# Block sums spread over 31 steps, weight casts in 68 pieces, four token buffers, and two-buffer product loads in an attention and feed-forward layer

## The chip, the cores and the metric

One Trainium2 chip; the same program runs on all 8 cores, each on its own data. The time of a run is the device time in microseconds of the slowest core. Core 2b+h computes half h (2048 rows) of batch entry b and needs the keys and values of all 4096 rows of that entry.

## The reference

```
x  = x + LN(h)*gamma + beta,  h = u + attn(u) @ Wo + bo,  u = LN(x)
x  = x + gelu(LN(x) @ w1 + b1) @ w2 + b2
attn: 16 heads of 64, rotary q and k, softmax(q k^T / 8) v
x (4, 4096, 1024) f32; Wqkv (1024, 3072); w1 (1024, 4096); w2 (4096, 1024)
```

## The kernel before

**Stage 0.** The 32 token tiles of x are normalised and transposed to feature-major bf16 (tile lnT, stored as ln_s in eight loads of 512 tokens), and keys, queries and values of the first four heads are projected.

**Attention** runs in 32 blocks of 32 steps (NSTEP = 1024), each block one pair of heads (p) by 512 queries (qi), in the order BLOCKS. A step is two score matmuls (event S, 128 keys), one exponential of 1024 columns on ScalarE into a ring of 8 slots, and the products with the values (event PV). One list SCHED, made by schedule(), orders the events for every engine; each engine walks through it and does its own part, held back only by its semaphore waits. An engine with no wait runs ahead of the steps. Eight steps are a cycle c; a step n has c, t = divmod(n + 5, 8). In t 0 to 5 of most cycles TensorE also does one sixth of an item each: R (keys or queries, with rotation on VectorE, squares on GpSimd and 8 small stores on SyncE), V (values), O (output projection of 128 rows, followed by two norms and a transpose TT), or F (256 hidden columns of the first feed-forward product for 512 rows, copied by VectorE to csn and stored by SyncE to pre_s, event FS). In these cycles all items use one pair of PSUM banks, so VectorE must empty it before the next item starts.

Items by cycle: R of group 1 in c 1 to 12 (loads 8 to 15), R and V of group 2 in c 13 to 40, R of group 3 in c 41 to 52, none in c 53 to 69, then O0 to O3, F0 and so on. Seven F items are left for after the last step.

**The sum of a block** (events B, pieces 0 to 6). Piece 0, some 6 steps after the block's last step: VectorE copies the PSUM result to pvcb (L1354). At lags of 8, 11, 12, 15, 22 and 24 steps after the block: SyncE moves the denominators to den8 (L741), VectorE takes reciprocals (L1359), SyncE stores them to rec_s (L744), waits for that and loads them spread over 64 partitions into recb (L751), VectorE multiplies (L1364, qao<-pvcb,recb), SyncE stores to attn_s (L758). The copy of the next block waits for the multiply of this one.

**Guard.** Before the first block of a group, its score bound negB_t is made from the squares of the last R items (events G and N: small matmuls and reductions, in order on VectorE with the rest). The guard of group 3 (event N at step 442) is needed by block 14, from step 448.

**GpSimd's DMA queue** carries token loads lnT<-ln_s (1 MB, two buffers by ld % 2, L502), weight loads with conversion (L489, L495), and the conversion of wo, w1 and w2 to bf16 in DRAM (cast_weights, L509, L515, L521) in 17 pieces, one at the event Q of each of the blocks 1 to 17: one of 2 MB, sixteen of 1 MB of output. The event W0 (at step 531 in the list) loads wo_s, bo, gamma and beta.

**After the last step** TensorE does the seven F items, then second(q, p): 128 matmuls for 256 output rows each (L998), which wait hidden unit by hidden unit for the Gelu of the stored products; ScalarE (hidden, L1133) reads each product g back from pre_s through four buffers, pre_t[g % 4], two in k_fm and two in csn. The csn buffers are also those of the F items, so products 2 and 3 are asked for only at event PL 2, step NSTEP + 40, and the other ones after that.

Of the kernel before, what the change touches and what calls it, by code (L numbers as in the profile page):

```python
# [9 lines left out]
AF = mybir.ActivationFunctionType  # L10
# [3 lines left out]
S = 4096  # L14
# [18 lines left out]
NSTEP = len(BLOCKS) * KC  # L33
# [27 lines left out]

def later_items():
# [26 lines left out]
ITEMS += LATER  # L89
O_ITEM = [next(i for i, x in enumerate(ITEMS) if x[0] == "O" and x[2] == o) for o in range(16)]  # L90
# [28 lines left out]
def schedule():  # L119

# [55 lines left out]
    for o, n in ((12, -40), (13, -30), (14, -20)):  # L176
        then.setdefault(NSTEP + n, []).extend([("X", o, 0), ("XA", o, 0)])
    for r in range(4):
        then.setdefault(KC * (BLOCKS.index((2 + r, 3)) + 1) + 7, []).append(("W2", r, 0))
    for x, i in enumerate(range(INSIDE, REST)):  # L180
        f = ITEMS[i][2]
        then.setdefault(NSTEP + 8 + 4 * x, []).extend([("I", i, 9), ("WL", f + 2, 0)])
        then.setdefault(NSTEP + 12 + 4 * x, []).append(("FS", f, 0))
    then.setdefault(NSTEP - 4, []).append(("PL", 0, 0))
    then.setdefault(NSTEP + 40, []).append(("PL", 2, 0))
    for n in range(NSTEP + 48):
# [27 lines left out]
        for piece, lag in ((1, 8), (2, 11), (3, 12), (4, 15), (5, 22), (6, 24)):  # L214
            if n - lag >= KC and (n - lag) % KC == 0 and (n - lag) // KC <= len(BLOCKS):
                ev.append(("B", (n - lag) // KC - 1, piece))
# [54 lines left out]
def build_nc():  # L271
# [39 lines left out]
           "wk0", "wk1", "wk2", "wk3", "wv0", "wv1", "ln0", "ln1", "cs0", "cs1",  # L311
# [36 lines left out]
    with (  # L348
# [138 lines left out]
        def _(gpsimd):  # L487
# [12 lines left out]
            def load_tokens(ld):  # L500
                c, k = LOADS[ld][2], ld % 2
                gpsimd.dma_start(  # L502
                    lnT[:, k * 4096:(k + 1) * 4096].rearrange("p (dc u) -> p dc u", u=512),
                    ln1s_r[:, c, :, :]).then_inc(sb.h("ln%d" % k), 16)

            def cast_weights(i):

                if i == 0:
                    gpsimd.dma_start(  # L509
                        wob_s.rearrange("p (cc u) -> p cc u", u=1024),  # L510
                        wo_d.rearrange("(cc p) u -> p cc u", p=128),
                    ).then_inc(sb.h("wc0"), 16)
                elif i < 9:
                    dc = i - 1
                    gpsimd.dma_start(  # L515
                        w1b_s.rearrange("p (h d u) -> p h d u", d=8, u=256)[:, :, dc, :],
                        w1_d[dc * 128:(dc + 1) * 128, :].rearrange("p (h u) -> p h u", u=256),
                    ).then_inc(sb.h("wc1"), 16)
                else:
                    o = (i - 9) * 4  # L520
                    gpsimd.dma_start(  # L521
                        w2b_s[:, o * 1024:(o + 4) * 1024].rearrange(
                            "p (hc u) -> p hc u", u=1024),
                        w2_d[o * 128:(o + 4) * 128, :].rearrange("(hc p) u -> p hc u", p=128),
                    ).then_inc(sb.h("wc2"), 16)
# [26 lines left out]
            for kind, i, k in SCHED:  # L552
                if kind == "Q" and 1 <= i <= 17:
                    cast_weights(i - 1)
                if kind == "W0":
# [7 lines left out]
                    gpsimd.wait_ge(sb.h("wc0"), 16)  # L563
# [9 lines left out]
                if kind == "WL" and i < 48:  # L573
                    if i == 0:
                        gpsimd.wait_ge(sb.h("wc1"), 128)
                    if i >= 2:
                        gpsimd.wait_ge(sb.h("item"), F_ITEM[i - 2] + 1)
                    load_w1(gpsimd, i)
                if kind == "W2":
                    j = BLOCKS.index((2 + i, 3))  # L580
                    if i == 0:
                        gpsimd.wait_ge(sb.h("wc2"), 128)
# [38 lines left out]
                if i == LOAD_END[ld] and 8 <= ld + 2 < len(LOADS):  # L621
                    gpsimd.wait_ge(sb.h("item"), i + 1)
                    if ld == 6:
                        for par in range(2):
                            gpsimd.wait_ge(sb.h("lo%d" % par), 16 * 4)
                    load_tokens(ld + 2)
# [38 lines left out]
        def _(sync):  # L665
# [31 lines left out]
            for kind, i, k in SCHED:  # L697
# [64 lines left out]
                if kind == "PL":  # L762


                    sync.wait_ge(sb.h("item"), F_ITEM[31] + 1)
                    for par in range(2):
                        sync.wait_ge(sb.h("ps%d" % par), 16 * (24 if i == 2 else 16))
                    load_product(i)
                    load_product(i + 1)
# [10 lines left out]
            for g in range(4, 48):  # L780
# [9 lines left out]
                sync.wait_ge(sb.h("gl"), 2 * (g - 4) + 2)  # L790
# [15 lines left out]
        def _(tensor):  # L806
# [26 lines left out]
            for kind, i, k in SCHED:  # L833
# [11 lines left out]
                if kind == "I":  # L845
                    what, ld, arg = ITEMS[i]
                    if i < NBASE:
                        g, vv, c = LOADS[ld]
                        ln = lnT[:, (ld % 2) * 4096:(ld % 2) * 4096 + 4096]
                    if k in (0, 9):  # L850
# [14 lines left out]
                        else:  # L865
                            tensor.wait_ge(sb.h("ln%d" % (ld % 2)), 16 * ((ld - 8) // 2 + 1))
# [183 lines left out]
        def _(scalar):  # L1050
# [430 lines left out]
```

## Time and profile before

| | |
|---|---|
| median of 3 runs | 1785.63 us (1781.85 to 1956.04) |
| profiled execution, device time | 1771.27 us |
| its span on the slowest core | 1769.2 us (cores 1746.5 to 1769.2) |
| mean granted TensorE clock, core 0 | 0.972 |
| busy: TensorE, ScalarE, VectorE, GpSimd | 1576.3, 1265.4, 651.2, 422.2 us |
| DMA: queue of GpSimd, queue of SyncE | 28.4%, 25.4% of 16 engines' span |

A span is the time from a core's first to its last instruction. Blocks are read by the starts of VectorE's copies L1354: between two of them lie 32 steps.

### The profile page before, as it was taken

Reading aid. Unit: us, or ns where it says so; the run is one execution under the profiler, and the core shown is the slowest. Engines: PE = TensorE matmul, PEld = TensorE weight load, DVE = VectorE, ACT = ScalarE, POOL = GpSimd, SP = SyncE. Lnnn points to the kernel's source line nnn. Section 1 sums busy time; section 2 is a strip of 40 time slices with the busy share of each in tenths; the row PEclk is TensorE's granted clock in tenths of the full one; section 3 lists DMA queues with packets and bytes.
Section 4 is the critical chain, followed back from the end, with each engine's and each line's share of the span. In section 5 each row is a group of like instructions: output and inputs, shape, how many; then the busy total and the mean of one; then the engine's idle time right before and its main releaser. Section 6 shows DMA issues by size and latency. Waiting matters only on the chain.

```text
span 1769.2 us, 35583 instructions; the slowest of 8 cores (1746.5 to 1769.2 us)
## 1 busy us (share of the span) xinstructions
PE 1576.3 (89%) x11801; PEld 786.6 (44%) x11844; DVE 651.2 (37%) x913; ACT 1265.4 (72%) x1288; POOL 422.2 (24%) x402
## 2 busy tenths in 40 slices
PE   2998987899999998578888999999999968999997
PEld 1443543455545444223344544555545423444443
DVE  3894654444433565010243155122552121601001
ACT  3464875799989887689999988999989904440220
POOL 0653332212112232100420240002420421123101
PEclk9998998999999999889999999999999999999999
DMA  9968868465444555930122533445645568594412
GB/s 228 296 199 200 167 150 198 80 116 101 107 105 100 135 136 141 115 110 22 55 93 73 167 127 107 125 129 177 209 154 194 176 193 237 184 337 153 143 48 72
DMA packets 126377, 259.06 MB, mean 146 GB/s; under 512 B 28288, under 2 KB 71424, under 8 KB 120960
## 3 DMA queue, kind: packets, MB, share of 16 engines
q0 software_dynamic: 48128, 116.40, 28.4%
q1 hardware_dynamic: 78080, 140.39, 25.4%
q8 instruction: 108, 1.77, 0.4%
q14 instruction: 61, 0.50, 0.1%
HBM read 214.52 MB, written 77.73 MB: 165 GB/s over the span
## 4 chain that ended last, share of the span: by engine, by line
PE 57%; DMA 15%; ACT 9%; DVE 8%; issue 6%; SPq 3%; POOL 1%; DVEq 0%; ACTq 0%; POOLq 0%
PE ps L905 18%; PE ps L972 18%; PE ps L945 9%; ACT ring L1123 7%; PE ps L998 7%; DMA den<-pvcb 3%; PE ps L1042 3%; DMA csn<-pre_s 3%; DMA wbuf<-wv 2%; SPq L724 2%; DMA recb<-rec_s 2%; DMA lnT<-ln_s 1%; DMA k_fm<-pre_s 1%; PE ps L895 1%; PE ps L889 1%
## 5 line engine op out<-in xcount | busy, mean ns | idle before, releaser
L1123 ACT ACTIVATE ring<-ps,negB_t 128x1024 bf16<-128x1024 f32 x1024 | 1096.7, 1115 | 161.1 <-PE ps L945 128.5
L972 PE MATMUL ps<-ring,v_tm 64*65 64x512 bf16 x4096 | 629.8, 381 | 15.3 <-DVE pvcb L1354 14.2
L945 PE MATMUL ps<-qao,k_fm 64*128 64x512 bf16 x2048 | 417.5, 383 | 56.3 <-ACT ring L1123 55.5
L972 PEld LDWEIGHTS ps<-ring,v_tm 64*65 64x65 bf16 x4096 | 247.4, 108 | 238.6 <-issue 115.7
L945 PEld LDWEIGHTS ps<-qao,k_fm 64*128 64x128 bf16 x2048 | 126.0, 95 | 190.2 <-issue 125.2
L905 PE MATMUL ps<-k_fm,wbuf 64*128 64x512 bf16 x1312 | 190.1, 380 | 9.4 <-DVE k_fm L1240 9.4
L1278 DVE COPY csn<-ps 128x1024 f32<-128x1024 f32 x48 | 58.8, 1225 | 260.7 <-PE ps L905 237.4
L605 POOL TENSOR_TENSOR sq_t<-stg 128x512 bf16<-128x512 bf16 x48 | 51.3, 1068 | 329.4 <-DVE stg L1184 327.2
L905 PEld LDWEIGHTS ps<-k_fm,wbuf 64*128 64x128 bf16 x1312 | 76.7, 94 | 77.0 <-issue 43.3
L481 POOL DMA_DIRECT2D wbuf<-w1b_s x48 | 26.2, 545 | 350.3 <-PE ps L905 313.1
L1373 DVE TENSOR_TENSOR pvcb<-ps,pvcb 128x1024 f32<-128x1024 f32 x8 | 9.8, 1224 | 219.5 <-PE ps L998 198.3
L1364 DVE TENSOR_TENSOR qao<-pvcb,recb 64x1024 bf16<-64x1024 f32 x32 | 45.9, 1435 | 111.3 <-DMA recb<-rec_s 111.3
L905 PE MATMUL ps<-k_fm,lnT 64*128 64x512 bf16 x512 | 74.5, 380 | 4.6 <-DVE negB_t L1345 4.6
L1354 DVE COPY pvcb<-ps 65x1024 f32<-65x1024 f32 x32 | 39.0, 1220 | 106.7 <-PE ps L972 106.5
L905 PE MATMUL ps<-lnT,v_tm 64*128 64x512 bf16 x384 | 60.2, 408 | 16.1 <-DMA lnT<-ln_s 11.4
L1171 DVE TENSOR_SCALAR rope_t<-ps,bkq_s 128x512 f32<-128x512 f32 x36 | 27.2, 755 | 116.5 <-PE ps L905 115.8
L905 PE MATMUL ps<-lnT,wbuf 64*128 64x512 bf16 x384 | 59.2, 401 | 7.2 <-DVE rope_t L1172 4.0
L1320 DVE TENSOR_TENSOR v_tm<-ps,bvb_s 128x512 bf16<-128x512 f32 x64 | 41.2, 688 | 54.5 <-PE ps L905 48.4
L895 PE MATMUL ps<-wbuf,lnT 128*128 128x512 bf16 x250 | 58.6, 379 | 2.2 <-DMA wbuf<-wv 1.7
L905 PE MATMUL ps<-lnT,k_fm 64*128 64x512 bf16 x384 | 54.8, 376 | 3.7 <-DVE v_tm L1320 3.7
L611 POOL TENSOR_TENSOR sq_s<-sq_t 128x512 bf16<-128x512 bf16 x48 | 55.3, 1152 | 10.0 <-POOL sq_t L606 9.7
L841 PE MATMUL ps<-ident_b,ring 128*128 128x128 bf16 x256 | 21.2, 230 | 34.0 <-ACT ring L1068 20.9
(166 smaller groups left out, 1728.1 us busy)
## 6 DMA issues: line engine op xcount, KB each, us to landing
lnT<-ln_s POOLq DMA_DIRECT2D x24, 1024.0 KB, 6.8
wbuf<-w1b_s POOLq DMA_DIRECT2D x48, 512.0 KB, 4.8
pre_s<-csn SPq DMA_DIRECT2D x48, 512.0 KB, 5.0
k_fm<-x SPq DMA_DIRECT2D x24, 512.0 KB, 11.2
k_fm<-pre_s SPq DMA_DIRECT2D x24, 512.0 KB, 6.8
csn<-pre_s SPq DMA_DIRECT2D x24, 512.0 KB, 6.1
csn<-csk SPq DMA_DIRECT2D x32, 256.0 KB, 3.9
csn<-snk SPq DMA_DIRECT2D x32, 256.0 KB, 5.2
```

Source lines behind the costliest of these rows:

```text
L605: gpsimd.tensor_mul(sq_t[:, 0:512], e, e).then_inc(sb.h("sqa"), 1)
L611: gpsimd.tensor_add(sq_s[:, (it % 2) * 512:(it % 2) * 512 + 512], sq_t[:, 0:512], sq_t[:, 512:1024]).then_inc(sb.h("sqs"), 1)
L895: last = tensor.matmul(banks(i)[k], lhs, rhs, start=(dc == 0), stop=(dc == NDC - 1))
L905: last = tensor.matmul(banks(i)[y], lhs, rhs, start=(dc == 0 and k == 0), stop=(dc == NDC - 1 and k == 5), tile_position=(half.start, 0))
L945: last = tensor.matmul(ps[:, b:b + 512], k_fm[half, p * S + kc * 128:p * S + kc * 128 + 128], q_t[half, (j % 2) * 512:(j % 2) * 512 + 512] ...
L972: last = tensor.matmul(pv_b[hh][0:65, :], v_tm[half, v0:v0 + 65], ring[half, r0:r0 + 512], start=(kc == 0 and k == 0), stop=(kc == KC - 1 ...
L998: last = tensor.matmul(ps[:, b:b + 512], h1_at(q, hc)[:, tok:tok + 128], w2_at(hc)[:, h * 512:(h + 1) * 512], start=(hc == 0), stop=(hc == ...
L1042: last = tensor.matmul(ps[:, b:b + 512], lhs, rhs, start=(dc == 0), stop=(dc == NDC - 1))
L1123: scalar.activation(ring[:, (n % RING) * 1024:(n % RING) * 1024 + 1024], ps[:, b:b + 1024], AF.Exp, bias=negB_t[:, p:p + 1], scale=0.125). ...
L1278: vector.tensor_copy(csn[:, (arg % 2) * 1024:(arg % 2) * 1024 + 1024], pair(i),).then_inc(sb.h("evac"), 1)
L1320: last = vector.tensor_add(v_r[:, 4 * vv:4 * vv + 4, kc + y, :].rearrange("p pr (h u) -> p pr h u", u=65)[:, :, :, 0:64], b.rearrange("p ( ...
L1364: vector.tensor_tensor(ao_t, pvc[0:64, :], recb[0:64, :], ALU.mult).then_inc(sb.h("ao"), 1)
```

## The change

- Sums: for all blocks but the last of each qi the lags are 8, 14, 15, 19, 29 and 31; for those four blocks they stay (END_LAGS).
- Casts: 68 pieces (4 of wo, 32 of w1, 32 of w2, each 0.25 MB of output, wo 0.5 MB), at new events C: two a cycle in c 13 to 30 (36 pieces, wo and w1), one a cycle in c 53 to 84 (w2).
- Token loads: loads 8 to 15 use four buffers (the two of lnT and two in k_fm); load wv(1) moves from the end of load 10 to that of load 6, wkq(2) from 8 to 9, wkq(3) from 12 to 17.
- O1, O2, O9 and O10 may follow their predecessor by one cycle instead of two. Worked out by the same rule, O0 to O3 stand at cycles 70, 71, 72, 74 (70, 72, 74, 76 before), F0 at 77 (79), O8 to O11 at 110, 111, 112, 114 (110, 112, 114, 116), and five F items are left at the end instead of seven.
- Products: EARLY is 7. Products 0 to 6 go through the two buffers in k_fm while the last F items run, each load behind the store of an F item (event PL x+2 with FS); products from 7 on go through all four.
- Loads and additions of x for O12 to O14 come at steps NSTEP - 90, -74 and -58 instead of -40, -30 and -20.

```diff
-        if o < 12 and first >= done[o // 4] + 38 and c >= last_o + 2:
+        gap = 1 if o in (1, 2, 9, 10) else 2
+        if o < 12 and first >= done[o // 4] + 38 and c >= last_o + gap:
...
+END_LAGS = [(8, 14, 15, 19, 29, 31), (8, 11, 12, 15, 22, 24)]
+LAST_BLOCKS = [max(j for j, b in enumerate(BLOCKS) if b[1] == q) for q in range(4)]
...
+EARLY = 2 + REST - INSIDE
+PRE_BUF = [g % 2 if g < EARLY else (2, 3, EARLY % 2, 1 - EARLY % 2)[(g - EARLY) % 4]
+           for g in range(48)]
...
-        then.setdefault(NSTEP + 12 + 4 * x, []).append(("FS", f, 0))
-    then.setdefault(NSTEP - 4, []).append(("PL", 0, 0))
-    then.setdefault(NSTEP + 40, []).append(("PL", 2, 0))
+        then.setdefault(NSTEP + 12 + 4 * x, []).extend([("FS", f, 0), ("PL", x + 2, 0)])
+    then.setdefault(NSTEP - 4, []).extend([("PL", 0, 0), ("PL", 1, 0)])
...
+        if t in (2, 6) and 13 <= c < 31:
+            ev.append(("C", 2 * (c - 13) + (t == 6), 0))
+        if t == 3 and 53 <= c < 85:
+            ev.append(("C", c - 17, 0))
...
+                gpsimd.wait_ge(sb.h("lo%d" % (c % 2)), 16 * (4 if ld < 10 else c // 2 + 1))
+                if LN_BEFORE[ld] == 7 and LN_BUF[ld] >= 2:
+                    gpsimd.wait_ge(sb.h("nrm"), NT)
+                else:
+                    gpsimd.wait_ge(sb.h("item"), LOAD_END[LN_BEFORE[ld]] + 1)
...
-                if kind == "Q" and 1 <= i <= 17:
-                    cast_weights(i - 1)
+                if kind == "C":
+                    cast_weights(i)
...
-                if i == LOAD_END[8]:
+                if i == LOAD_END[6]:
+                    load_wv(1)
+                if i == LOAD_END[9]:
                     load_wkq(2)
-                if i == LOAD_END[10]:
-                    load_wv(1)
-                if i == LOAD_END[12]:
+                if i == LOAD_END[17]:
                     load_wkq(3)
...
+                if PRE_BEFORE[g] is not None:
+                    sync.wait_ge(sb.h("gl"), 2 * PRE_BEFORE[g] + 2)
+                elif PRE_BUF[g] < 2:
+                    sync.wait_ge(sb.h("item"), F_ITEM[31] + 1)
+                for par in range(2):
+                    if g == 0:
+                        sync.wait_ge(sb.h("ps%d" % par), 16 * 16)
+                    if g == EARLY:
+                        sync.wait_ge(sb.h("ps%d" % par), 16 * 24)
```

## Rows read from the trace of the kernel before

**Rows 1.** The page, part 1: busy time, share, instructions

```profile
PE 1576.3 (89%) x11801; PEld 786.6 (44%) x11844; DVE 651.2 (37%) x913; ACT 1265.4 (72%) x1288; POOL 422.2 (24%) x402
```

**Rows 2.** Windows, exponentials only: length, ACT busy (count), clock, DMA share, GB/s

```profile
208.64:253.99 45.35, 34.57 (x32) 0.96 0.73 152
253.99:308.35 54.36, 34.75 (x33) 0.87 0.83 185
308.35:353.02 44.67, 31.72 (x30) 0.92 0.43 81
353.02:462.16 109.14, 103.98 (x97) 1.00 0.53 101
...
400.00:420.00 20.00, 19.33 (x19) 1.00 0.25 52
...
462.16:539.26 77.10, 69.47 (x65) 1.00 0.53 112
...
575.65:619.89 44.24, 37.48 (x36) 0.96 0.52 135
619.89:660.73 40.84, 34.77 (x33) 0.96 0.58 143
660.73:707.76 47.03, 34.87 (x33) 0.92 0.56 135
707.76:760.12 52.36, 30.39 (x30) 0.79 0.92 146
```

**Rows 3.** Windows, all engines: length; busy of PE, PEld, DVE, ACT, POOL; clock; DMA

```profile
826.39:858.90 32.51, 26.25 (x192) 11.20 (x192) 2.64 (x3) 32.51 (x33) 14.60 (x10) 1.00 0.19 53
...
1157.64:1193.38 35.74, 35.74 (x323) 19.57 (x320) 7.35 (x7) 34.54 (x33) 2.11 (x4) 1.00 0.44 133
...
1416.68:1449.47 32.79, 26.01 (x110) 10.97 (x112) 9.80 (x9) 3.82 (x5) 2.64 (x5) 0.95 0.59 189
1449.47:1492.35 42.88, 29.89 (x129) 12.90 (x130) 1.23 (x2) 18.26 (x28) 12.51 (x9) 0.88 0.81 245
```

**Rows 4.** VectorE in order of time: last rotation, the sums' multiply, idle before

```profile
153.95 0.68 DVE L1315 TENSOR_TENSOR stg<-rope_t 128x512 bf16<-128x512 f32 x1
...
237.15 1.22 DVE L1364 TENSOR_TENSOR qao<-pvcb,recb 64x1024 bf16<-64x1024 f32 x1 [7.74 <-DMA recb<-rec_s]
...
376.01 1.22 DVE L1364 TENSOR_TENSOR qao<-pvcb,recb 64x1024 bf16<-64x1024 f32 x1 [6.37 <-DMA recb<-rec_s]
...
690.71 1.22 DVE L1364 TENSOR_TENSOR qao<-pvcb,recb 64x1024 bf16<-64x1024 f32 x1 [6.09 <-DMA recb<-rec_s]
...
754.69 1.22 DVE L1364 TENSOR_TENSOR qao<-pvcb,recb 64x1024 bf16<-64x1024 f32 x1 [22.04 <-DMA recb<-rec_s]
```

**Rows 5.** ScalarE in order of time: two exponentials after a long wait

```profile
590.23 1.11 ACT L1123 ACTIVATE ring<-ps,negB_t 128x1024 bf16<-128x1024 f32 x1 [4.03 <-PE ps L945]
...
756.30 3.13 ACT L1123 ACTIVATE ring<-ps,negB_t 128x1024 bf16<-128x1024 f32 x3 [17.07 <-DVE negB_t L1345]
```

**Rows 6.** GpSimd in order of time: start of the token loads, burst of casts

```profile
156.52 0.62 POOL L502 DMA_DIRECT2D lnT<-ln_s  x1 [9.04 <-DMA ln_s<-lnT]
...
710.54 2.99 POOL L521 DMA_DIRECT2D w2b_s<-w  x4
```

**Rows 7.** The page, part 6: DMA issue of tokens, KB, median us to landing

```profile
lnT<-ln_s POOLq DMA_DIRECT2D x24, 1024.0 KB, 6.8
```

**Rows 8.** The chain that ended last, in order of time: start, us, what

```profile
268.86 25.29 DMA lnT<-ln_s
...
713.58 17.38 DMA den<-pvcb
731.40 10.90 DMA rec_s<-rec
742.42 12.10 DMA recb<-rec_s
```

**Rows 9.** TensorE in order of time, first pass of the second product

```profile
1465.15 5.16 PE L998 MATMUL ps<-v_tm,ring 128*128 128x512 bf16 x16 [12.06 <-ACT ring L1133]
```

More of the change, by code:

```diff
@@ L59 @@
 NBASE = len(ITEMS)
+LN_BUF = [(ld - 8) % 4 if 8 <= ld < 16 else ld % 2 for ld in range(len(LOADS))]
+LN_TURN = [sum(LN_BUF[x] == LN_BUF[ld] for x in range(8, ld + 1)) for ld in range(len(LOADS))]
+LN_BEFORE = [max((x for x in range(ld) if LN_BUF[x] == LN_BUF[ld]), default=7)
+             for ld in range(len(LOADS))]
 def later_items():
@@ L88 @@
 LATER, CYCLES, INSIDE, REST = later_items()
+END_LAGS = [(8, 14, 15, 19, 29, 31), (8, 11, 12, 15, 22, 24)]
+LAST_BLOCKS = [max(j for j, b in enumerate(BLOCKS) if b[1] == q) for q in range(4)]
 ITEMS += LATER
+EARLY = 2 + REST - INSIDE
+PRE_BUF = [g % 2 if g < EARLY else (2, 3, EARLY % 2, 1 - EARLY % 2)[(g - EARLY) % 4]
+           for g in range(48)]
+PRE_BEFORE = [max((x for x in range(g) if PRE_BUF[x] == PRE_BUF[g]), default=None)
+              for g in range(48)]
+PRE_TURN = [PRE_BUF[:g + 1].count(PRE_BUF[g]) for g in range(48)]
 O_ITEM = [next(i for i, x in enumerate(ITEMS) if x[0] == "O" and x[2] == o) for o in range(16)]
@@ L175, in schedule @@
     then.setdefault(8 * min(CYCLES) - 5 - 24, []).append(("W0", 0, 0))
-    for o, n in ((12, -40), (13, -30), (14, -20)):
+    for o, n in ((12, -90), (13, -74), (14, -58)):
         then.setdefault(NSTEP + n, []).extend([("X", o, 0), ("XA", o, 0)])
@@ L213, in schedule @@
                 ev.append(("B", steps[-1] // KC, 0))
-        for piece, lag in ((1, 8), (2, 11), (3, 12), (4, 15), (5, 22), (6, 24)):
-            if n - lag >= KC and (n - lag) % KC == 0 and (n - lag) // KC <= len(BLOCKS):
-                ev.append(("B", (n - lag) // KC - 1, piece))
+        for j in range(max(0, n // KC - 2), min(n // KC, len(BLOCKS))):
+            if n - KC * (j + 1) in END_LAGS[j in LAST_BLOCKS]:
+                ev.append(("B", j, 1 + END_LAGS[j in LAST_BLOCKS].index(n - KC * (j + 1))))
         if t == 7:
@@ L380, in ln_tile, with ln_buf @@
             return ring[:, (t % 2) * DM:(t % 2) * DM + DM]
+        def ln_buf(ld):
+            b = LN_BUF[ld]
+            if b < 2:
+                return lnT[:, b * 4096:b * 4096 + 4096]
+            return k_fm[:, (2 + b) * S:(3 + b) * S]
         def angles(ld):
@@ L506, in cast_weights @@
             def cast_weights(i):
-                if i == 0:
+                if i < 4:
                     gpsimd.dma_start(
-                        wob_s.rearrange("p (cc u) -> p cc u", u=1024),
-                        wo_d.rearrange("(cc p) u -> p cc u", p=128),
+                        wob_s[:, i * 2048:(i + 1) * 2048].rearrange("p (cc u) -> p cc u", u=1024),
+                        wo_d[i * 256:(i + 1) * 256, :].rearrange("(cc p) u -> p cc u", p=128),
                     ).then_inc(sb.h("wc0"), 16)
-                elif i < 9:
-                    dc = i - 1
+                elif i < 36:
+                    dc, part = divmod(i - 4, 4)
@@ L515, in cast_weights @@
                     gpsimd.dma_start(
-                        w1b_s.rearrange("p (h d u) -> p h d u", d=8, u=256)[:, :, dc, :],
-                        w1_d[dc * 128:(dc + 1) * 128, :].rearrange("p (h u) -> p h u", u=256),
+                        w1b_s.rearrange("p (h d u) -> p h d u", d=8, u=256)[
+                            :, part * 4:part * 4 + 4, dc, :],
+                        w1_d[dc * 128:(dc + 1) * 128, part * 1024:(part + 1) * 1024].rearrange(
+                            "p (h u) -> p h u", u=256),
@@ L620, in _ @@
                     load_wkq(1)
[L621 to L626, printed above, removed]
-                if i == LOAD_END[8]:
+                for later in range(8, len(LOADS)):
+                    if i == LOAD_END[LN_BEFORE[later]]:
+                        load_tokens(later)
+                if i == LOAD_END[6]:
+                    load_wv(1)
+                if i == LOAD_END[9]:
                     load_wkq(2)
-                if i == LOAD_END[10]:
-                    load_wv(1)
-                if i == LOAD_END[12]:
+                if i == LOAD_END[17]:
                     load_wkq(3)
@@ L777, in _ @@
                     ).then_inc(sb.h("ps%d" % (i % 2)), 16)
-            for g in range(4, 48):
+            for g in range(EARLY, 48):
                 if g == 12:
```

39 lines of the change are left out of this document (16 added, 23 removed).

## The prediction

> **What bounds the kernel now.** I read the busy times first, then the length of every attention block, then what VectorE, ScalarE and GpSimd waited for where a block is long, then the chain of waits. TensorE is busy for 89% of the span, ScalarE for 72% [rows 1]; so what can be won lies in the rest of TensorE's time, in the places where both engines stand still. The measure of a block is the time between two copies of its sum, 32 steps. With R or V items and no stall it is a third of the 109.14 us window, 36.4 us; with F items 35.7 us, TensorE busy throughout; without items 32.5 us, ScalarE busy throughout [rows 2, 3]. Against 36.4 us the blocks that end at 254, 308 and 353 us are 9.0, 18.0 and 8.3 us too long, the two in 462 to 539 us together 4.3, the next three listed 7.8, 4.4 and 10.6 us. The one from 707.76 to 760.12 lies mostly in cycles without items; taken at 34 us it is 18.4 us too long [rows 2]. These are 81 us of stalls. The last stretch to read is the end: 32.8 us for seven F items, 42.9 us for the first 128 matmuls of the second product, with one stall of 12.06 us for a Gelu [rows 3, 9]. The rest of the second product runs at TensorE's pace, so what is won ahead of it stays won.
>
> **Where the stalls come from.** In long blocks VectorE stands at the multiply of a sum, waiting for recb: 7.74, 6.09 and 22.04 us [rows 4], and as VectorE works in order, the banks of the next item, the guard and the copy of the next sum wait behind it. The data are late because DMAs are: the token load took 25.3 us where the median is 6.8, the three DMAs of one sum 17.4, 10.9 and 12.1 us [rows 7, 8]. In 353 to 462 us the multiply also waited (6.37 us) but the blocks kept their 36.4 us: a wait of some 6 us at that place costs nothing [rows 2, 4].
>
> **Part 1, start of attention.** GpSimd waits 9.04 us at the token load of buffer 0 for the store of the last tokens, and the squares that the first guard needs stand behind it [rows 6]. After the change that load waits for the even stores alone; the last store is waited for only ahead of load 9, behind those squares. The squares can then start when VectorE's rotation is done, at 153.95 + 0.68 = 154.6 us, instead of at 157.1 behind the load [rows 4, 6]. Gain 2.5 us; bounds 0 and 9.0 [rows 6]. The added load of wv(1) there is 1 MB behind other transfers, and its users come in cycle 13: free.
>
> **Part 2, blocks 1 to 3 (208 to 353 us).** The casts of wo and three of w1 leave this stretch, and loads 12 to 15 are issued four loads ahead, so the 25.3 us wait for tokens goes. What is late next is VectorE itself: it has the rotation of an R item in every cycle and reaches the copy of a sum late. What that costs I take from group 3, which has the same item pattern: 40.84 us, and 44.24 us where a guard falls into the block (ScalarE waits 4.03 us there) [rows 2, 5]. 45.35, 54.36 and 44.67 become 40.8, 40.8 and 44.2: gain 18.6 us. Upper bound all 35.3 us, lower bound 9.0, if only half of the 18 us of the middle block goes.
>
> **Part 3, blocks 4 to 8 (353 to 539 us), where the casts go.** A cycle here is 36.4/4 = 9.1 us, so cycles 13 to 30 are 164 us. One 1 MB cast: the window of 109.14 us at a share of 0.53 holds three, without one the share is 0.25, so (0.53 - 0.25) x 109.14 / 3 = 10.2 us of all 16 engines [rows 2]. The new load: eight MB of w1 82 us, 2 MB of wo 20, wkq(3), moved here, 10, and the rest 0.25 x 164 = 41; together 153 of 164 us, a share of 0.93. GpSimd's issues cost it nothing that anyone waits for: 36 of about 0.6 us in 164 us on an engine that is mostly idle; but its waits (token loads, rotations) bunch the pieces, up to six at once. How long does a sum take then? At a share of 0.73 the first one took from 208.64 to 237.15, 28.5 us from copy to multiply [rows 2, 4]. The new lag of 29 puts the multiply 23 steps after the copy, 23 x 36.4/32 = 26.2 us, against 18.2 us before. Some 2.3 us late, with some room behind it: I take 1.5 us a block for four blocks, a loss of 6.0 us. Bounds: nothing (the lags cover it), and the three DMAs of the block at 707.76 in every one of them (first rival). Token loads are issued 27 us or more ahead of their use here and can wait behind a few pieces.
>
> **Part 4, the two blocks of 462 to 539 us and group 3 (575 to 708 us).** One 1 MB cast leaves the start of each. The block of 47.03 us held 6.09 us at the multiply [rows 2, 4]; with seven more steps (8 us) that wait is gone and 41 remains: 6.0 us. In the pair of 77.10 us the excess is 4.3 us, of which I take 2.5. The other two I leave as they are, since what is in them (copy behind a rotation, guard) stays. Together 8.5 us, bounds 2 and 17.
>
> **Part 5, the block of 52.36 us.** Here the change does less than it says. GpSimd has no wait between the last R item and W0, so in the kernel before it issued four casts of 1 MB at once at 710.54 us [rows 6], and in the new one fourteen of 0.25 MB stand at the same place: 10.5 MB read and written instead of 12. The DMAs of the sum then take the same 40.4 us [rows 8], and the multiply comes at 754.7 again. What changes is the order on VectorE: the guard (step 442) was behind the multiply (lag 22, step 438) and is now ahead of it (lag 29, step 445). So block 14 isn't held at step 448 for 17.07 us [rows 5]; it runs on to about step 453, where the first product with the values needs the copy of block 13, which is behind the multiply. Five steps of 1.02 us: gain 5.0 us. Bounds 0 and 18.4. That the small DMAs of a sum don't wait for all that is queued shows in 17.4 us against 12 MB of casts ahead of it [rows 6, 8]; the Trainium skill (DMA: Bandwidth & Descriptors, "Queues, rings and completion order") says that each engine goes round its queues packet by packet, and by that cutting a DMA into four helps no sum while others are queued behind it, which is how I have counted.
>
> **Part 6, items of the feed-forward.** Two F items move from the end into cycles that had none; each makes a cycle of 32.5/4 = 8.1 us one of 8.9 [rows 3]: a loss of 1.6 us. O items in adjacent cycles press VectorE's and GpSimd's norms together; nothing in the trace shows that. I take 1.5 us, bounds 0 and 8 (the 4.03 us of a late guard, twice [rows 5]). The w2 pieces and the x loads lie in stretches with a DMA share of 0.19 to 0.5 [rows 3]: free; without that cover a piece would cost a quarter of 10.2 us.
>
> **Part 7, the end.** 32.79/7 = 4.7 us an F item; five are 23.4, so 9.4 us go [rows 3]. The first pass had 27.7 us of matmuls in 42.88 us. Now the Gelus of products 0 to 6 are done beside the F items. The pass starts at about 1440 and has 14 of 32 hidden units ready, 12.1 us of work, to 1452. Product 7 may be loaded only when the last F item is stored, about 1449, and is there at 1456; from then it goes at the pace it had (28 Gelus, 14 products, in the 26 us up to the last ones at 1490, 1.85 us each): nine more, 1473, and the pass ends at 1475.5, 35.4 us after its start instead of 42.9. 7.5 us more. Against it: five loads of 0.5 MB more beside the F items, which themselves wait for weights at a share of 0.59 [rows 3]; 0.5 us an item, 2.5 us. SyncE meets new waits, for a Gelu two products back; behind them stand the stores of the F items, but each such Gelu is done some 4 us earlier. Gain 14.4 us, bounds 6.9 (the second half lost) and 16.9.
>
> **Sum.** 2.5 + 18.6 - 6.0 + 8.5 + 5.0 - 3.1 + 14.4 = 39.9 us. Against the profiled 1771.3 us that is 1731; this execution is 14 us under the median of the runs shown, 1785.6, so the forecast for the median is 1746 us. About 2% (36 us) is what a measurement of this kernel can tell from no change; the forecast is just beyond it.
>
> **Rivals.** (1) *The casts fill the DMA engines in cycles 13 to 30, and each sum there takes as long as in the burst.* Then copy to multiply is 754.69 - 707.76 = 46.9 us, the next copy waits for it, and the five blocks from 353 to 539 us take about 48 us each: 12 x 5 = 60 us lost instead of 6. Time 1746 + 54 = 1800, slower than before. It decides from a chain of about 36 us on, the length of a block. For it: 0.93 is near the 0.92 of that block [rows 2]. Against it: the w1 pieces have descriptors a fourth as long, and beside them the chain took 28.5 us. The Trainium skill speaks against small pieces (DMA: Bandwidth & Descriptors, "Bandwidth": batch to 1 MiB or more); what it would do here is this rival. No run here shows a 0.25 MB cast. Chance 0.12. (2) *The DMA load gives part back*: the F items slow down, part 7 is 7, parts 2 and 4 are at their lower bounds (9 and 2). Then 40 - 7.5 - 9.6 - 6.5 = 16 us, 1769. For it: the group 3 rows also had casts in them. Chance 0.25. (3) *Spread pieces let the sums through everywhere*: part 3 costs nothing (+6), part 5 gives 18 instead of 5 (+13), part 2 four more: 63 us, 1723. For it: the bursts are the rows with the longest waits. Against it: the fourteen pieces have nothing to space them. Chance 0.18. (4) *The change doesn't spread what it says*: contained in part 5 for w2; for w1 and wo, bunches of six pieces (1.5 MB of output) at a block's end would leave waits as now, and parts 3 and 4 cost 10 more: 1756, chance 0.1.
>
> **How the numbers follow.** The forecast has 0.35. The range takes in rivals 2, 3 and 4 but not 1, with 10 us for the terms beside: 1719 to 1779. Faster by over 2% means under 1750: the forecast for the larger part (0.27), rival 3 (0.18), and bits of 2 and 4 (0.07) give 0.52. Slower by over 2% needs more than 1821, rival 1 and more: 0.04. The rest 0.44.
>
> **What would show it.** Blocks 1 and 2 near 41 us, no token wait above 5 us; blocks of 36 to 39 us in cycles 17 to 33 with a DMA share above 0.8; still a burst of casts after the last R item, with the guard of group 3 no longer waited for, and a block of 45 us or more there; the end's first pass 16 us earlier by its distance from the last exponential. I am wrong if the chain of a sum in cycles 13 to 30 exceeds 36 us, or if the burst is gone.

## The result, and the profile after

The median went from 1784.16 us (4 runs) to 1763.9 us (4 runs, 1762.85 to 1764.9); the ratio is 0.989 with a 95% interval of 0.987 to 0.991. In some executions of every version the cores of a die show a lower granted clock and take some per cent longer (1956.04 us in one of the four of before); the ratios in this document leave these out. The kernel is 19 to 20 us faster, half of what was forecast, and the gain of 1.1% is clear of the noise but under the 2% that the forecast named. The profiled execution took 1764.9 us, its span on the slowest core (core 3) 1763.4 us.

One core of one execution is a small sample: the cores of the kernel before ended between 1746.5 and 1769.2 us. The profiler recorded all eight cores, so from here on blocks are compared by their mean over the cores, again between the starts of two copies of the sum (now L1392). "End" is the time from the last copy to the end of the span.

| mean of 8 cores, us | before | after | forecast | difference |
|---|---|---|---|---|
| up to the copy of block 0 | 206.6 | 207.2 | | +0.6 |
| blocks 1 to 3 | 139.6 | 121.9 | | -17.7 |
| blocks 4 to 8 | 185.8 | 185.2 | | -0.6 |
| blocks 9 to 12 | 169.2 | 160.5 | | -8.7 |
| blocks 13 to 15 | 116.0 | 112.5 | | -3.5 |
| together, parts 1 to 5 | 817.2 | 787.3 | -28.6 | -29.9 |
| blocks 16 to 31, part 6 | 588.4 | 624.3 | +3.1 | +35.9 |
| end, part 7 | 354.3 | 341.6 | -14.4 | -12.7 |
| mean span | 1759.9 | 1753.1 | | -6.8 |

What was meant to become faster did, by nearly the expected amount, but for the start of attention, where nothing was won; four fifths of the gain were lost in the second half of attention, where a loss of 3 us was expected. (The mean span of this one pair of profiles shows 7 us, the timed runs 19 to 20: the profiled execution of before was 13 us under its median.)

The windows of the exponentials on the slowest core, as in [rows 2], columns length, ScalarE busy and count, clock, DMA share, GB/s. Up to 728.39 us they answer to [rows 2]; the last seven are blocks 17 to 19 and 27 to 30:

```profile
207.07:247.90 40.83, 34.55 (x32) 0.96 0.57 146
247.90:287.03 39.13, 34.62 (x33) 1.00 0.50 149
287.03:329.62 42.59, 31.75 (x30) 0.96 0.87 129
329.62:442.31 112.69, 104.14 (x97) 1.00 0.89 132
442.31:516.33 74.02, 69.47 (x65) 1.00 0.51 111
552.71:596.77 44.06, 37.51 (x36) 0.96 0.33 103
...
678.42:728.39 49.97, 33.36 (x33) 0.86 0.93 140
827.47:865.68 38.21, 36.08 (x36) 1.00 0.26 61
865.68:909.55 43.87, 31.32 (x31) 0.88 0.52 128
909.55:947.72 38.17, 34.84 (x33) 1.00 0.50 118
1208.78:1253.20 44.42, 35.65 (x34) 0.96 0.50 155
1253.20:1301.33 48.13, 32.95 (x31) 0.89 0.45 148
1301.33:1347.97 46.64, 34.87 (x33) 0.93 0.52 172
1347.97:1391.97 44.00, 34.69 (x33) 0.92 0.48 165
```

The first blocks have the length that group 3 had; the casts make a DMA share of 0.89 where 0.53 stood, and three blocks there take 112.7 us on this core instead of 109.1 (means over the cores 111.2 and 109.1). VectorE in order of time, as in [rows 4] (start, us, line, operation, idle before it), the sums of blocks 1, 4 and 12:

```profile
247.90 1.22 DVE L1392 COPY pvcb<-ps 65x1024 f32<-65x1024 f32 x1
259.43 0.20 DVE L1397 RECIPROCAL rec<-den 128x8 f32<-128x8 f32 x1
277.83 1.56 DVE L1402 TENSOR_TENSOR qao<-pvcb,recb 64x1024 bf16<-64x1024 f32 x1
...
366.00 1.22 DVE L1392 COPY pvcb<-ps 65x1024 f32<-65x1024 f32 x1 [0.61 <-PE ps L1010]
378.78 0.20 DVE L1397 RECIPROCAL rec<-den 128x8 f32<-128x8 f32 x1 [0.33 <-DMA den<-pvcb]
402.64 1.22 DVE L1402 TENSOR_TENSOR qao<-pvcb,recb 64x1024 bf16<-64x1024 f32 x1 [6.10 <-DMA recb<-rec_s]
...
678.42 1.22 DVE L1392 COPY pvcb<-ps 65x1024 f32<-65x1024 f32 x1
698.85 0.20 DVE L1397 RECIPROCAL rec<-den 128x8 f32<-128x8 f32 x1 [13.37 <-DMA den<-pvcb]
703.76 0.16 DVE L1383 TENSOR_REDUCE negB_t<-ps 128x2 f32<-128x4 f32 x1 [3.38 <-PE ps L963]
727.00 1.22 DVE L1402 TENSOR_TENSOR qao<-pvcb,recb 64x1024 bf16<-64x1024 f32 x1 [23.08 <-DMA recb<-rec_s]
```

The wait of 7.74 us at the first multiplies is gone; in the full stretch a sum takes up to 36.6 us from copy to multiply on this core, with 6.10 us of wait left, and up to 38.2 us on core 2. Block 12's sum takes 48.6 us, and the guard negB_t now comes ahead of the multiply. GpSimd there, as in [rows 6], and ScalarE, as in [rows 5]:

```profile
681.20 7.19 POOL L560 DMA_DIRECT2D w2b_s<-w  x14
```

```profile
731.60 1.11 ACT L1161 ACTIVATE ring<-ps,negB_t 128x1024 bf16<-128x1024 f32 x1 [16.16 <-PE ps L983]
```

Fourteen casts in one burst; the wait of 17.07 us for the guard became one of 16.16 us for the copy behind the multiply.

**Where the loss is.** GpSimd in order of time in blocks 28 to 30: L569 loads x, L580 to L585 are the addition for an O item, L512 loads the weights of an F item, L625 those of w2:

```profile
1298.79 0.53 POOL L512 DMA_DIRECT2D wbuf<-w1b_s  x1 [8.52 <-PE ps L943]
1299.37 0.53 POOL L569 DMA_DIRECT2D v_tm<-x  x1
1307.81 1.19 POOL L580 TENSOR_SCALAR rope_t<-v_tm,rstd,nb 128x1024 f32<-128x1024 f32 x1 [7.91 <-DMA v_tm<-x]
1309.14 2.35 POOL L584 TENSOR_TENSOR rope_t<-rope_t,v_tm 128x1024 f32<-128x1024 f32 x1
1311.46 2.34 POOL L585 TENSOR_TENSOR v_tm<-v_tm,bet_s 128x1024 f32<-128x1024 f32 x1
1313.75 0.60 POOL L625 DMA_DIRECT2D k_fm<-w2b_s  x1
1314.35 0.53 POOL L625 DMA_DIRECT2D v_tm<-w2b_s  x1
1314.87 0.53 POOL L512 DMA_DIRECT2D wbuf<-w1b_s  x1
```

GpSimd waits 7.91 us for x and works 6 us, then issues 2 MB of w2, and only then, at 1314.87, the weights of an F item. Their buffer was free some 5 us earlier, when TensorE had done its last matmuls of the item before (1309.6). TensorE in order of time, the item that needs them:

```profile
1327.74 1.47 PE L943 MATMUL ps<-k_fm,wbuf 64*128 64x512 bf16 x6 [6.20 <-DMA wbuf<-w1b_s]
```

12.9 us from issue to arrival, behind the 2 MB. For O14 it happens again (TensorE waits 5.48 us at 1371.40); at O13 no load of w2 stands in between, and TensorE has no such wait. The blocks 17, 18, 27 and 28 are another matter: O items stand in adjacent cycles there.

### The profile page after: what moved, and what is told of

Its sections match the earlier page's. It is cut to its first block, busy times and chain, and to the rows that moved or that the text cites. A ratio compares the mean times of both kernels' runs of the same rounds, so it can differ in the third digit from the quotient of the medians.

```text
span 1763.4 us, 35770 instructions; the slowest of 8 cores (1731.2 to 1763.4 us)
## 1 busy us (share of the span) xinstructions
PE 1581.3 (90%) x11876; PEld 791.2 (45%) x11876; DVE 645.0 (37%) x913; ACT 1268.4 (72%) x1288; POOL 451.4 (26%) x453
## 3 DMA queue, kind: packets, MB, share of 16 engines
q1 hardware_dynamic: 78080, 140.39, 25.7%
## 4 chain that ended last, share of the span: by engine, by line
PE 66%; DMA 12%; DVE 7%; ACT 7%; issue 5%; SPq 1%; POOL 1%; DVEq 0%; ACTq 0%; POOLq 0%
PE ps L943 19%; PE ps L1010 18%; PE ps L1036 11%; PE ps L983 9%; ACT ring L1161 6%; PE ps L1080 3%; PE ps L933 3%; DMA wbuf<-wv 2%; DMA wbuf<-w1b_s 2%; DMA den<-pvcb 1%; DMA recb<-rec_s 1%; DMA sq_s<-attn_s 1%; DMA rec_s<-rec 1%; SPq L769 1%; DMA csn<-pre_s 1%
## 5 line engine op out<-in xcount | busy, mean ns | idle before, releaser
L943 PE MATMUL ps<-k_fm,wbuf 64*128 64x512 bf16 x1376 | 203.4, 387 | 23.5 <-DVE k_fm L1278 11.8
L642 POOL TENSOR_TENSOR sq_t<-stg 128x512 bf16<-128x512 bf16 x48 | 50.5, 1051 | 298.4 <-DVE stg L1222 295.4
L943 PEld LDWEIGHTS ps<-k_fm,wbuf 64*128 64x128 bf16 x1376 | 81.2, 95 | 97.5 <-issue 63.4
L512 POOL DMA_DIRECT2D wbuf<-w1b_s x48 | 25.9, 541 | 383.2 <-PE ps L943 347.4
L1392 DVE COPY pvcb<-ps 65x1024 f32<-65x1024 f32 x32 | 39.0, 1220 | 93.8 <-PE ps L1010 93.4
L1358 DVE TENSOR_TENSOR v_tm<-ps,bvb_s 128x512 bf16<-128x512 f32 x64 | 41.2, 688 | 55.2 <-PE ps L943 48.3
L1402 DVE TENSOR_TENSOR qao<-pvcb,recb 64x1024 bf16<-64x1024 f32 x32 | 41.5, 1296 | 52.9 <-DMA recb<-rec_s 52.7
L643 POOL TENSOR_TENSOR sq_t<-stg 128x512 bf16<-128x512 bf16 x48 | 55.5, 1156 | 0.0
```

The lines of the kernel that those rows point to most:

```text
L642: gpsimd.tensor_mul(sq_t[:, 0:512], e, e).then_inc(sb.h("sqa"), 1)
L643: gpsimd.tensor_mul(sq_t[:, 512:1024], o, o).then_inc(sb.h("sqb"), 1)
L943: last = tensor.matmul(banks(i)[y], lhs, rhs, start=(dc == 0 and k == 0), stop=(dc == NDC - 1 and k == 5), tile_position=(half.start, 0))
L1402: vector.tensor_tensor(ao_t, pvc[0:64, :], recb[0:64, :], ALU.mult).then_inc(sb.h("ao"), 1)
```

## The experiments

All tables below are means over the eight cores of one profiled execution. Where timed executions are given with a ratio, it is against the kernel before on the same chip.

**1. The x loads back at their old steps** (e1).

```diff
-    for o, n in ((12, -90), (13, -74), (14, -58)):
+    for o, n in ((12, -40), (13, -30), (14, -20)):
```

> The changed kernel with the x loads and additions of O12 to O14 back at steps NSTEP - 40, -30, -20. Theory A (GpSimd stands at the additions, for x and then for 6 us of work, ahead of the weight loads of the F items, and these then also queue behind the 2 MB loads of w2): the last blocks before the end, 48.1, 46.6 and 44.0 us in the changed kernel, go back to about 40, 41 and 36 us; 16 to 22 us faster, 1742 to 1748. Rival (the DMA engines are simply fuller there): the blocks stay above 44 us and the time within 5 us of 1764.

**2. All O items two cycles apart** (e2).

```diff
-        gap = 1 if o in (1, 2, 9, 10) else 2
+        gap = 2
```

> The changed kernel with all O items at least two cycles apart, so seven F items are left for the end and EARLY is 9. Theory B (adjacent O items are late because x of the fourth waits for a buffer that the first frees, and because two norms fall into one cycle on VectorE): the four blocks around O0 to O3 lose 12 us of their length, the block of 44.4 us at O8 to O10 loses 8; two F items more at the end cost 9.4, in the cycles that lose them they give 1.6; in all 8 to 14 us faster, 1750 to 1756. Rival (the w2 pieces, which run in the same cycles, slow the loads of x, weights and attention): those blocks stay as long as they are and the kernel becomes 5 to 8 us slower by the two F items, 1769 to 1772.

**3. Both** (e3).

> Both edits together. If theories A and B are both right and independent: the sum of the two gains, 24 to 36 us, 1728 to 1740. If one stall only covered the other: no better than the better of the two.

| mean of 8 cores, us | before | after | e1 | e2 | e3 |
|---|---|---|---|---|---|
| blocks 17 to 19 | 108.3 | 120.3 | 119.3 | 108.5 | 108.5 |
| blocks 27 and 28 | 76.7 | 88.4 | 88.6 | 77.2 | 76.8 |
| block 29 | 40.3 | 44.4 | 38.0 | 40.0 | 40.1 |
| block 30 | 35.7 | 43.5 | 35.7 | 44.0 | 35.7 |
| last copy | 1405.6 | 1411.6 | 1397.0 | 1383.4 | 1381.4 |
| end | 354.3 | 341.6 | 342.4 | 350.1 | 350.2 |
| mean span | 1759.9 | 1753.1 | 1739.4 | 1733.5 | 1731.6 |

The device times of the profiled executions are 1752.4, 1749.4 and 1742.5 us; for e1 and e2 this is the one time that can be compared, so no ratio is given; that of e3 is 0.975 (0.968 to 0.982). Each edit takes away its own stall and leaves the other's. The early x costs 14.2 us in blocks 29 and 30; adjacent O items 23.4 us in blocks 17 to 19, 27 and 28. The two overlap: with O items apart the early x costs only block 30, 8.3 us, and with late x adjacent O items make block 29 2.1 us shorter, so that blocks 16 to 31 as a whole lose 20.2 us by them (609.3 in e1, 589.2 in e3), the two F items that come inside with them included. Adjacency gives back 8.6 us at the end by its two F items (350.2 against 341.6). Together the two edits take 35.0 us out of blocks 16 to 31, of the 35.9 that were lost there; the last copy moved by only 30.2 us, since blocks 1 to 15, which they don't touch, came out 5.5 us longer in this execution. The last copy of e3 is where the forecast had put that of the changed kernel. The expected rivals (fuller DMA engines; the w2 pieces) fall: the w2 pieces are in e2 and e3 as well, and blocks 17 to 19 are short.

Some expectations missed: e1 left block 28 long (48.3 us, expected about 40), since that block belongs to the O items, and took 14 us off the mean span instead of 16 to 22; e3 came at 1742.5 us, not at 1728 to 1740, since the two gains overlap and blocks 1 to 15 were long.

**4. The addition 12 steps after its load** (e5), to see whether it is the wait on GpSimd or the transfer.

```diff
-        then.setdefault(NSTEP + n, []).extend([("X", o, 0), ("XA", o, 0)])
+        then.setdefault(NSTEP + n, []).append(("X", o, 0))
+        then.setdefault(NSTEP + n + 12, []).append(("XA", o, 0))
```

> The changed kernel with the x loads of O12 to O14 still at NSTEP - 90, -74, -58, but each addition 12 steps after its load. Over the 8 cores the blocks 29 and 30 (by their sums' copies) are 44.4 and 43.5 us on average in the changed kernel, 38.0 and 35.7 with load and addition late. Theory A (GpSimd waits for x at the addition, with w2's loads and the F items' weight loads behind it): the waits of 8 to 10 us go, only the 6 us of work stay, and block 30 is back at 36 to 37, block 29 at 38 to 40. Rival (the loads of x themselves crowd the DMA engines against the weights): both stay above 42.

Block 29 took 38.0, block 30 35.9 us, the same as with late loads. The loads of x stand at the same early steps, so their traffic is harmless; the wait and the work ahead of the weight loads were the cause (the w2 loads, too, now go out before the addition, at 1294.59 us). GpSimd there (same lines, one number higher), now with a w1b_s load at every 8.9 us:

```profile
1303.13 0.53 POOL L513 DMA_DIRECT2D wbuf<-w1b_s  x1 [7.50 <-PE ps L944]
1312.01 0.53 POOL L513 DMA_DIRECT2D wbuf<-w1b_s  x1 [8.35 <-PE ps L944]
1312.57 1.19 POOL L581 TENSOR_SCALAR rope_t<-v_tm,rstd,nb 128x1024 f32<-128x1024 f32 x1
...
1318.52 0.60 POOL L570 DMA_DIRECT2D v_tm<-x  x1
1320.89 0.53 POOL L513 DMA_DIRECT2D wbuf<-w1b_s  x1 [1.76 <-PE ps L944]
```

**5. The early x in the kernel before** (e7), everything else as it was.

> The kernel before with one edit: x loads and additions of O12 to O14 at NSTEP - 90, -74, -58. With all else as before, theory A gives what the changed kernel with two-cycle O items showed: block 30 from 35.7 to about 44 us, block 29 unchanged, so the last copy 8 us later, and the end no shorter (354 us on average). If the stall needs the changed kernel's other parts (w2 pieces, adjacent O items): no difference.

Block 30 took 43.1 us instead of 35.7, block 29 40.3 as before, the end 354.1. The cost belongs to this edit alone. The last copy came at 1415.1, 9.5 us later than before: 7.4 of them in block 30, and 4.6 in blocks 1 to 3, which this edit doesn't touch: by so much they scatter from one execution to the next.

**6. One adjacent pair in each group** (e8, with late x).

```diff
-        gap = 1 if o in (1, 2, 9, 10) else 2
+        gap = 1 if o in (1, 9) else 2
```

> Changed kernel with late x, and only O1 and O9 adjacent to their predecessor (the third O again two cycles after the second); one F item less moves inside. Blocks 17 to 19 are 120.2 us on average with two adjacent pairs and 108.3 with none. Theory B1 (three O items in a row run out of x buffers and of VectorE's time for their norms, a threshold): one pair costs under 3 us, 109 to 111. Theory B2 (every adjacent pair costs the same): half, 114.

Blocks 17 to 19 took 36.3, 40.2 and 37.0, together 113.6 us, against 108.5 with no pair and 119.3 with two: every pair costs the same, some 5 us, and there is no threshold. In blocks 27 to 30 it is 157.7, between 152.6 and 162.3. What was not expected: the end took 342.0 us with six F items left, as with five (341.6), while seven cost 350. The profiled execution took 1733.4 us.

**7. The old lags in the changed kernel** (e4).

```diff
-END_LAGS = [(8, 14, 15, 19, 29, 31), (8, 11, 12, 15, 22, 24)]
+END_LAGS = [(8, 11, 12, 15, 22, 24), (8, 11, 12, 15, 22, 24)]
```

> The changed kernel with the old lags of the sums (8, 11, 12, 15, 22, 24) for every block. If the longer lags are what carries the sums through the full DMA engines of cycles 13 to 30, the five blocks from 330 us on, 186.7 us together, grow by about 8 us each where the wait for recb (up to 6 us idle now at lag 29) becomes 8 us longer; with the guard of group 3 behind the multiply again, 5 us more: 25 to 45 us slower, 1789 to 1809. If moving the casts did the work and the lags little: within 8 us of 1764.

**8. The new lags in the kernel before** (e9), nothing else.

> The kernel before with the new lags alone (casts, token buffers, O items, products as before). If the lags alone carry the sums through late DMAs, the waits for recb at the multiply go: blocks 1 to 3, 139.6 us on average of the cores before and 121.9 changed, to 128 to 133 (the token wait of the middle one stays), block 12 from 46.9 to 41, block 13 from 49.8 to about 46; in all 12 to 18 us off the last copy (1405.6). If the moved casts and the token buffers are what shortened blocks 1 to 3: they stay above 135.

| mean of 8 cores, us | before | new lags alone (e9) | all but the lags (e4) | after |
|---|---|---|---|---|
| blocks 1 to 3 | 139.6 | 134.7 | 132.7 | 121.9 |
| blocks 4 to 8 | 185.8 | 183.2 | 203.0 | 185.2 |
| blocks 9 to 12 | 169.2 | 163.5 | 162.4 | 160.5 |
| blocks 13 to 15 | 116.0 | 105.8 | 116.2 | 112.5 |
| together | 610.6 | 587.2 | 614.3 | 580.1 |
| last copy | 1405.6 | 1384.4 | 1442.6 | 1411.6 |

In e4 VectorE at the sums of blocks 2, 3 and 4 (as above):

```profile
322.40 1.22 DVE L1402 TENSOR_TENSOR qao<-pvcb,recb 64x1024 bf16<-64x1024 f32 x1 [17.67 <-DMA recb<-rec_s]
...
371.02 1.22 DVE L1402 TENSOR_TENSOR qao<-pvcb,recb 64x1024 bf16<-64x1024 f32 x1 [12.41 <-DMA recb<-rec_s]
...
417.27 1.22 DVE L1402 TENSOR_TENSOR qao<-pvcb,recb 64x1024 bf16<-64x1024 f32 x1 [14.63 <-DMA recb<-rec_s]
```

The device time of e4 is the same as before's: ratio 1.000 (0.996 to 1.005). So the moved casts need the longer lags: without them blocks 4 to 8 take 17.2 us more than before, and that is more than is saved in blocks 1 to 3 and 9 to 12 together (13.7).

The lags alone are worth 21 us of the last copy, and their single execution, 1759.4 us, is as good as the whole change; put into the kernel that has everything else, they are worth 34 us in blocks 1 to 15 (614.3 against 580.1). The two edits help each other, so the gain of 17.7 us in blocks 1 to 3 can't be split into shares: the lags alone make 4.9 of it (about the scatter), all the rest alone 6.9. Block by block it is plainer. Blocks 1 and 2 took 96.9 us before, 80.5 in e4 and 79.6 in the changed kernel: there it is the casts gone and the token buffers. Block 3, where the casts now begin, took 42.7 us before, 52.3 in e4 and 42.3 in the changed kernel: there the lags take back what the casts cost.

One thing more shows in e9: block 13, 49.8 us before and 46.2 in the changed kernel, took 40.1 us with the lags alone. All else in the change costs 6.1 us there; fourteen queued pieces (10.5 MB read and written) in place of four casts (12 MB) are what differs in the queue there, but which edit it is was not separated, and the cores scatter by 13 us and more.

Of the expectations, e4's 8 us a block was too much for blocks 4 to 8 (3.6) and its 10 us in block 3 not foreseen; in e9 blocks 1 to 3 (128 to 133 us), block 13 (46) and the last copy (12 to 18 us earlier) all came out beside what was expected. In e9 the token load is still late, from the chain in order of time:

```profile
261.42 26.30 DMA lnT<-ln_s
```

**9. The w2 pieces really one a cycle** (e6): e3, with each piece made to wait for the scores of its own cycle.

```diff
                 if kind == "C":
+                    if i >= 36:
+                        gpsimd.wait_ge(sb.h("scr"), 8 * (i + 17) - 4)
                     cast_weights(i)
```

> The kernel with both edits back (late x, all O items two cycles apart), and each of the 32 pieces of w2 made to wait on GpSimd for the scores of its own cycle (a constant of the score semaphore), so that they are one a cycle as the list has them. If the burst of fourteen pieces and what follows it makes the block after the last R item long (48.9 us on average of the cores, 35 to 53), that block falls to 34 to 38 us, the guard and the sum no longer waited for: 11 to 14 us faster than the kernel with both edits back. Rival: the 3.5 MB of wo, bo, gamma and beta, which keep their place, hold the sum's DMAs as well; then they do it one block later and at most 4 us are won.

Block 13 fell from 48.9 us in e3 to 34.2 us, on every core (34 to 35; 39 to 53 in e3). VectorE at the sum of block 12, and the windows of blocks 13 and 14:

```profile
671.98 1.22 DVE L1394 COPY pvcb<-ps 65x1024 f32<-65x1024 f32 x1
681.02 0.20 DVE L1399 RECIPROCAL rec<-den 128x8 f32<-128x8 f32 x1 [1.86 <-DMA den<-pvcb]
697.44 0.16 DVE L1385 TENSOR_REDUCE negB_t<-ps 128x2 f32<-128x4 f32 x1 [9.13 <-PE ps L965]
697.63 1.22 DVE L1404 TENSOR_TENSOR qao<-pvcb,recb 64x1024 bf16<-64x1024 f32 x1
```

```profile
671.98:705.85 33.87, 30.23 (x30) 0.95 0.34 60
705.85:739.10 33.25, 32.91 (x34) 1.00 0.28 49
```

The DMA share is 0.34 where it was 0.93. The 3.5 MB of wo and the vectors, now issued at 780.92 us, held nobody up: the expected rival falls. The pacing has a small price further on, 1.8 us in block 18 (38.3 against 36.5). The median is 1720.3 us; the ratio to before is 0.968 (0.960 to 0.975), the mean span 1711.8 us. No version tried is clearly better.

**10. Fewer early products** (e11), e6 with EARLY at 7 and seven F items left.

```diff
-EARLY = 2 + REST - INSIDE
+EARLY = REST - INSIDE
...
-        then.setdefault(NSTEP + 12 + 4 * x, []).extend([("FS", f, 0), ("PL", x + 2, 0)])
+        then.setdefault(NSTEP + 12 + 4 * x, []).append(("FS", f, 0))
+        if x + 2 < EARLY:
+            then.setdefault(NSTEP + 12 + 4 * x, []).append(("PL", x + 2, 0))
```

> The paced kernel with two products fewer through the two buffers beside the F items (EARLY 7 instead of 9), seven F items left as there. With five or six F items left the end was 341 to 342 us after the last copy, with seven 350; 4.7 us an item would give 351 and 346 for seven and six. If the number of early products is what costs (products 7 and 8 of nine wait in SyncE's queue ahead of those that use the csn buffers), the end falls to 343 to 346 us. If it is the F items themselves: 349 to 352.

The end took 349.4 us, as with nine (349.8): it is the F items, not the early products. The ratio to before is 0.967 (0.963 to 0.970).

**11. e6 with one adjacent pair in each group** (e12), six F items left.

> The paced kernel with O1 and O9 adjacent to their predecessors, six F items left at the end instead of seven. With one adjacent pair in each group, blocks 17 to 19 and 27 to 30 were 5 us longer each (146.1 and 157.7 against 141.0 and 152.6), and the end 342.0 instead of 350.2 us. If the 8 us of the end belong to the sixth item: the last copy on average at 1372 (1362.0 in the paced kernel), the end at 342, the mean span 1714 against 1711.8, within 0.3% of it. If they were chance between chips: the end stays at 345 to 350 and the kernel is 5 to 10 us slower than the paced one.

Last copy 1372.2, end 343.2, mean span 1715.3 us; ratio 0.974 (0.968 to 0.980). The step of the end between seven and six items is real, 6.6 us here, and the two pairs eat it up (blocks 16 to 19 4.4 us, 27 to 30 6.1). Why leaving six F items instead of seven gives 7 to 8 us and five instead of six nothing stays open.

## Why the prediction was right and where it failed

The forecast of 1746 us was 18 us too low, inside its range of 1719 to 1779; the direction was right, the size half. Of its chances, the 0.52 for a gain of over 2% lost to the 0.44 for less. That the time fell into the range is partly luck: a loss of 36 us in part 6 was in no term and no rival, and it fits only because the range was wide and the other parts held. Point by point, forecast against the means over the cores:

- **Part 1** (2.5 us): the squares started 153.0 instead of 157.2 us on the profiled cores, but the first copy came on average 0.6 us later. Nothing was won; this scatters by more than it is worth.
- **Parts 2 and 4** (18.6 and 8.5 us): 17.7 us in blocks 1 to 3, and 0.6 and 8.7 us in blocks 4 to 8 and 9 to 12. Taking group 3's blocks as the model for group 1 gave 40.8 us; they took 39.4 and 40.2. Right, with one thing the working didn't have: block 3 comes to its 42.3 us only because of the lags (52.3 without them, e4).
- **Part 3** (a loss of 6 us in blocks 4 to 8, a gain of 2.5 of part 4 in the same blocks): -0.6 us measured where +3.5 was expected. The DMA share came as worked out (0.89 over 330 to 442 us, 0.93 expected). The chain of a sum took up to 36.6 us on the profiled core and up to 38.2 on core 2. So the sign that the prediction had named for being wrong, a chain of over 36 us, did come, if barely and on three of the eight cores; its price stayed small (on core 2 the sum of block 4 took 38.1 us and block 5 40.6 instead of 36.4). That the lags hold this up, e4 shows: blocks 4 to 8 take 17.8 us more without them.
- **Part 5** (5 us): 3.6 us in block 13. The burst, the order of guard and multiply, and the new wait for the copy came as described, 16.16 us for the 17.07. e6 shows what the block was worth: 14.7 us. And e9 shows that the new lags alone would have made it 9.7 us shorter (40.1 us): the working took the fourteen pieces for no worse than the four casts, which is not shown by any run and doubtful by this one.
- **Part 6** is the step that failed: 35.9 us of loss against 3.1, in two terms, which e3 undoes but for less than 1 us. First, "the w2 pieces and the x loads lie in stretches with a DMA share of 0.19 to 0.5: free". The share was right and was the wrong question. The moved event has two halves, a load and an addition that waits for it, and GpSimd works in order; I counted the DMA and not the wait ahead of the w2 loads and F weights queued behind it. Naming what is queued behind the moved wait would have shown it: in the kernel before the same additions stand at -40 to -20, where the next 2 MB load of w2 is past. Price: 14.2 us (e1, e5), 7 to 8 in a kernel with spaced O items (e7, e2). Second, adjacent O items: 1.5 us taken, bound 8, measured 20.2 us net with the two F items inside (1.6 of the forecast), 5 for each pair (e1, e8, e3). The bound came from a row (a late guard) that had nothing to do with an O item. The nearest rows were the blocks of the kernel before that hold an O item or follow one: 36.0, 42.9 and 40.0 us for blocks 21 to 23, 35.8, 39.9 and 41.3 for 27 to 29 on the profiled core, where F items alone take 35.7. That is 10 to 12 us for four O items even when they stand apart.
- **Part 7** (14.4 us): 12.7. The split is not as worked out: the products' part is 4.1 us (e3 against before) where 5.0 was forecast (7.5 less 2.5), the F items' part 8.6 where 9.4 was, but the second is not linear in the items. The first pass ended at +58.6 us after the last copy on the profiled core, 17 us earlier than before, as forecast (16 to 17).

Of the rivals, the first (full DMA engines) did not happen: its five blocks of 48 us came as 185.2 us with the new lags and as 203.0 even without them (e4); the second had the right size of result for a wrong reason, since parts 2 and 7 held; the third is much of what e6 made happen, with the two edits of e3 beside it; the fourth was true for w2 and was already in the sum.

## What to carry to other kernels

Before moving a step, list what waits behind it on its in-order engine, its own waits included: a DMA share says nothing about that. Placing transfers in a schedule list does not place them in time on an engine that runs ahead; one wait on a progress semaphore for each piece did, and gave 14.7 us. Lengthening the time allowed for a chain of small DMAs was the strongest single edit (21 us alone), and here it is what made it possible to fill the DMA engines elsewhere. Edits that help each other have no shares of their own: test each alone and each left out.

## What the runs showed of the hardware

Two instructions of VectorE took 2.6 and 3.2 times as long beside GpSimd's arithmetic. In the changed kernel at the adjacent O items, VectorE in order of time, the same operations free and beside L580 to L585 on GpSimd (868.25 to 874.69 us), GpSimd there, and TensorE behind them:

```profile
860.56 0.80 DVE L1263 TENSOR_SCALAR rope_t<-v_tm,mv,rs 128x1024 bf16<-128x1024 f32 x1
861.28 1.28 DVE L1250 SCALAR_TENSOR_TENSOR rope_t<-rope_t,mv,bvb_s 128x1024 f32<-128x1024 f32 x1
...
869.90 2.58 DVE L1263 TENSOR_SCALAR rope_t<-v_tm,mv,rs 128x1024 bf16<-128x1024 f32 x1 [0.90 <-ACT rs L1135]
872.40 3.37 DVE L1250 SCALAR_TENSOR_TENSOR stg<-stg,mv,bvb_s 128x1024 f32<-128x1024 f32 x1
...
869.59 2.34 POOL L584 TENSOR_TENSOR rope_t<-rope_t,v_tm 128x1024 f32<-128x1024 f32 x1
871.90 2.79 POOL L585 TENSOR_TENSOR v_tm<-v_tm,bet_s 128x1024 f32<-128x1024 f32 x1
...
879.77 1.47 PE L943 MATMUL ps<-lnT,sq_s 64*128 64x512 bf16 x6 [4.83 <-DVE k_fm L1278]
```

0.80 became 2.58 us and 1.28 became 3.37. GpSimd's L584 ran from 869.59 to 871.93 us and L585 from 871.90 to 874.69; the two long instructions of VectorE end 0.6 and 1.1 us behind them, at 872.48 and 875.77. The Trainium skill (SBUF — State Buffer, section "Who interferes with whom") describes operations of the two engines that exclude each other for a whole instruction: the one that was issued first goes first. By that rule VectorE would wait for GpSimd's instruction to end and then run in its usual time, to 872.7 and 876.0 us (an estimate: GpSimd's ends and 0.80 and 1.28 us), and the trace agrees within 0.3 us. TensorE waited 4.83 us for the transposed tile, whose copy stands behind these two on VectorE. That may be part of what an adjacent pair costs; no run separates it from another wait there, 13.88 us of GpSimd for a free buffer of x, up to 863.40 us.

Small DMAs under a full queue: with fourteen casts of 0.25 MB queued, the sum of block 12 took 48.6 us from copy to multiply on the profiled core, with four of 1 MB 46.9 us [rows 4] (means over the cores 44.7 and 44.4). Cutting the queued work into smaller DMAs didn't let the small ones through; spacing it did, at 25.7 us (mean 25.9).
